# GpSimd takes the multiply by the choice's number for three of four groups of an expert router's tables

### What does this kernel compute?

```python
x = x + _L0_attn_a_ref(_layernorm(x), ...)          # retention
x = x + _L0_ffn_ref(_layernorm(x), Wg, bg, w1, w2)  # experts
x = x + _L0_attn_b_ref(_layernorm(x), ...)          # recurrence
x = x + _L0_ffn_ref(_layernorm(x), Wg, bg, w1, w2)  # experts again

def _moe(x, Wg, bg, w1, w2):                        # E = 8, K = 2, DIM = 256, DFF = 512
    t = x.reshape(-1, D)
    probs = jax.nn.softmax(t @ Wg.T + bg, axis=-1)
    topw, topi = jax.lax.top_k(probs, K)
    topw = topw / jnp.sum(topw, axis=-1, keepdims=True)
    combine = jnp.sum(jax.nn.one_hot(topi, E) * topw[..., None], axis=1)
    ...                                             # per expert: silu(gate) * up, then w2, times combine
```

### Which lines change?

For groups 0, 1 and 2 the multiply that fills `number[:, 1]` moves from VectorE to GpSimd, same operands, shape and type; VectorE keeps the one of group 3. GpSimd waits for the group's tile marks, VectorE for GpSimd before it writes a buffer of tile marks again (group 2 after GpSimd's group 0, group 3 after its group 1). TensorE waits for GpSimd's count in groups 0 to 2, and for a new semaphore in group 3.

```diff
@@ gpsimd
                     pool.tensor_tensor(rstd[:, part], vare[:, part], expo[:, part], ALU.pow).then_inc(ln_rstd, 1)
 
+                pool.wait_ge(casts_ready, 2)
+                for g in range(GROUPS - 1):
+                    pairs = slice(g * PAIRS, (g + 1) * PAIRS)
+                    pool.wait_ge(tiles_marked, g + 1)
+                    pool.tensor_tensor(number[:, 1, pairs, :, :], in_its_tile[:, g % 2, :, :, :],
+                                       count[:, 0:CHOICES].rearrange("p (i two) -> p i two", two=2)[:, pairs, :].unsqueeze(2)
+                                       .to_broadcast([P, PAIRS, NTILES, 2]), ALU.mult).then_inc(choice_numbers, 1)
+
                 pool.wait_ge(route_step, TO_ROW)
@@ tensor
-                    pe.wait_ge(choice_numbers, g + 1)
+                    if g < GROUPS - 1:
+                        pe.wait_ge(choice_numbers, g + 1)
+                    else:
+                        pe.wait_ge(last_choice_numbers, 1)
@@ vector
                     if g >= 2:
                         dve.wait_ge(partition_numbers, g - 1)
+                        dve.wait_ge(choice_numbers, g - 1)
                     dve.tensor_tensor(in_its_tile[:, g % 2, :, :, :], table(NTILES), for_each(tile_of[:], NTILES),
                                       ALU.is_equal).then_inc(tiles_marked, 1)
                     dve.tensor_tensor(at_row[:, pairs, :, :], table(P), for_each(in_tile[:], P), ALU.is_equal) \
                         .then_inc(rows_marked, 1)
-                    dve.wait_ge(tiles_marked, g + 1)
-                    dve.tensor_tensor(number[:, 1, pairs, :, :], in_its_tile[:, g % 2, :, :, :],
-                                      for_each(count[:, 0:CHOICES], NTILES), ALU.mult).then_inc(choice_numbers, 1)
+                    if g == GROUPS - 1:
+
+                        dve.wait_ge(tiles_marked, g + 1)
+                        dve.tensor_tensor(number[:, 1, pairs, :, :], in_its_tile[:, g % 2, :, :, :],
+                                          for_each(count[:, 0:CHOICES], NTILES), ALU.mult).then_inc(last_choice_numbers, 1)
```

More of the change, by code:

```diff
@@ L858, in experts @@
         choice_numbers = sem("choice_numbers")
+        last_choice_numbers = sem("last_choice_numbers")
         choices_in_psum = sem("choices_in_psum")
```

### Where does the old version spend its time?

How to read it: one execution, slowest core, us unless ns; L and a number is a source line. 1 busy time by engine, 2 the same in 40 slices (tenths; PEclk the granted TensorE clock), 3 DMA queues, 4 the chain that set the end, 5 groups by cost and what they waited for, 6 DMA issues and landing times. The chain is left out here.

```text
span 1399.6 us, 34514 instructions
## 1 busy us (share of the span) xinstructions
PE 1153.0 (82%) x13832; PEld 796.4 (57%) x13832; DVE 908.4 (65%) x1889; ACT 617.7 (44%) x1311; POOL 549.5 (39%) x534
## 2 busy tenths in 40 slices
PE   5999999966299999478989999898986547999960
PEld 3566666645188888234555555555554336888850
DVE  4677777656755665568587796877745276665545
ACT  2333333322245555234647466473734233555537
POOL 1233232312167777234150532415231114777740
PEclk9999999987699999699999999999998767999985
DMA  8032222106923333200101011000000095333338
GB/s 312 4 106 87 82 92 92 62 1 220 353 88 106 102 104 102 79 31 2 32 3 32 3 32 32 4 32 3 2 2 2 5 385 156 105 103 102 102 121 312
DMA packets 62282, 125.65 MB, mean 90 GB/s; under 512 B 7600, under 2 KB 43184, under 8 KB 59184
## 3 DMA queue, kind: packets, MB, share of 16 engines
q1 hardware_dynamic: 48496, 86.20, 17.5%
q0 software_dynamic: 13632, 37.24, 8.6%
HBM read 79.63 MB, written 43.78 MB: 88 GB/s over the span
## 5 line engine op out<-in xcount | busy, mean ns | idle before, releaser
L997 POOL DMA_INDIRECT ffn_xs<-xn_rows,ffn_from_row x142 | 138.1, 972 | 132.7 <-DVE ffn_to_row L1367 80.2
L1003 POOL DMA_INDIRECT y_rows<-ffn_ys,ffn_to_row x142 | 140.7, 991 | 52.6 <-issue 33.8
L1152 PE MATMUL ffn_ps_h<-ffn_w_high,ffn_xst 128*128 x568 | 157.1, 398 | 0.4 <-issue 0.3
L1390 DVE TENSOR_TENSOR ffn_act_in<-ffn_silu_g,ffn_ps_h 128x256 f32<-128x256 f32 x142 | 59.9, 422 | 140.3 <-ACT ffn_silu_g L1037 140.3
L1037 ACT ACTIVATE ffn_silu_g<-ffn_ps_h 128x256 f32<-128x256 f32 x142 | 54.5, 384 | 145.9 <-PE ffn_ps_h L1152 145.9
L1172 PE MATMUL ffn_ps_o<-ffn_w,ffn_act_t 128*128 x284 | 118.3, 440 | 0.4 <-DVE ffn_act_t L1395 0.4
L1152 PEld LDWEIGHTS ffn_ps_h<-ffn_w_high,ffn_xst 128*128 128x128 f32 x568 | 98.3, 191 | 20.2 <-issue 1.2
L1737 POOL TENSOR_TENSOR rec_mixed_w<-rec_mixed_w,rec_xnt 128x512 f32<-128x512 f32 x16 | 17.2, 1092 | 209.5 <-DVE rec_mixed_w L2524 209.5
L1152 PE MATMUL ffn_ps_h<-ffn_w_low,ffn_xst 128*128 x284 | 89.4, 396 | 0.0
L548 DVE TENSOR_TENSOR ret_probs<-ret_score,ret_causal 128x2048 f32<-128x2048 f32 x32 | 73.3, 2292 | 21.7 <-PE ret_score L412 21.7
L261 POOL TENSOR_TENSOR ret_roped<-ret_rope_t 128x512 f32<-128x512 f32 x32 | 40.6, 1268 | 106.1 <-DVE ret_rope_t L541 106.1
(11 more groups left out here) (323 smaller groups left out, 2811.0 us busy)
## 6 DMA issues: line engine op xcount, KB each, us to landing
home<-y_rows SPq DMA_DIRECT2D x26, 512.0 KB, 5.0
ffn_w_high<-w_split SPq DMA_DIRECT2D x8, 1024.0 KB, 10.0
ffn_w_low<-w_split SPq DMA_DIRECT2D x8, 1024.0 KB, 10.5
ffn_w<-w_split SPq DMA_DIRECT2D x8, 1024.0 KB, 14.3
ret_w_raw<-in_f_w SPq DMA_DIRECT2D x12, 512.0 KB, 5.8
w_split<-ret_w_high SPq DMA_DIRECT2D x12, 512.0 KB, 2.6
w_split<-ret_w_low SPq DMA_DIRECT2D x12, 512.0 KB, 4.4
xn_rows<-home SPq DMA_DIRECT2D x12, 512.0 KB, 11.0
```

Of the source, the lines that this page charges most:

```text
L997: pool.indirect_dma_start(xs[:, n % UNROLL, :], None, xn_rows[:], bass.IndirectOffsetOnAxis(ap=from_row[:, n:n + 1], axis=0)) \
L1003: pool.indirect_dma_start(y_rows[:], bass.IndirectOffsetOnAxis(ap=to_row[:, m:m + 1], axis=0), ys[:, m % UNROLL, :], None).then_inc(ys_sto ...
L1152: mm = pe.matmul(ps_h[:, u % 2, :], one_pass(xst[:, u % 2, part, k, :]), one_pass(w1[w_part][k][:, bass.ds(e, E_COLUMNS)]), start=(part + ...
L1390: dve.tensor_tensor(act_in[:, u % 2, :], silu_g[:, u % 2, :], ps_h[:, u % 2, FF:2 * FF], ALU.mult) \
```

### How long did it take before?

| | |
|---|---|
| median of 3 | 1396.53 us (1392.89 to 1402.61) |
| profiled execution, its own time | 1401.44 us |
| span of its profile | 1399.6 us |
| mean granted TensorE clock | 0.926 |
| busy: PE (matmul) | 1153.0 us, 82% |
| busy: PE weight load | 796.4 us, 57% |
| busy: DVE (VectorE) | 908.4 us, 65% |
| busy: ACT (ScalarE) | 617.7 us, 44% |
| busy: POOL (GpSimd) | 549.5 us, 39% |

### What did the forecast say?

VectorE was taken to set the pace, with the chain moving to GpSimd and nearly all of the at most 4.0 us gain going. Hold-ups of GpSimd then lost 1 us per layer, 2 us in all: 1398.5 us, range 1391.5 to 1407.5.

### Faster or slower?

Change in run time: +0.72%.

The changed kernel took 1407.76 us (median of 10, 1403.19 to 1411.05) against 1397.15 us for the kernel before in the same comparison (median of 10). The ratio is 1.0072, with a 95% interval of 1.0056 to 1.0088: slower by 7.8 to 12.3 us.

The account below looks back on a forecast made before the run.

Parts of the forecast that it names:

- VectorE bounds the stretch: Routing before the first gather, in both layers: VectorE works without a gap from 361.80 to 371.72 us, 2.47 us per group.
- The gain: Three multiplies at a pitch of 0.66 us leave VectorE: 1.98 us per layer, at most 4.0 us or 0.3%.
- GpSimd's multiply takes 2.42 to 2.81 us: Estimate for each moved multiply of 1136 columns, from GpSimd's f32 operations of 1092 to 1268 ns for 512 columns.
- GpSimd would be held up about 0.4 us per operation: VectorE's dense operations on the same memory delay GpSimd's moved multiplies: 1 us lost per layer, 2 us in all.
- the chain moves to GpSimd: VectorE's last marks wait for their buffer until 367.8; TensorE ends near 372.9 against 373.10, about 0.2 us gained per layer.
- The rival: In the routing, VectorE and GpSimd take turns on SBUF: 5.8 us per layer, 1408 us; slower by over 1% got 0.06.

### Why the time stayed within 1% and the size of the loss was missed

**Main cause.** The change made the kernel slower by 0.7% (1397.15 to 1407.76 us) because, while GpSimd multiplies two tiles in SBUF, a VectorE operation with both inputs in SBUF does not run beside it, and the other way round: one waits until the other is done. VectorE sets the pace of this piece of routing with such operations. So moving a multiply to GpSimd takes 0.66 us off VectorE and puts 1.94 us of GpSimd's time into VectorE's stream. A group goes from 2.46 to 3.69 us, three groups make 3.7 us, and the routing runs twice. This is shown by runs. With VectorE keeping all its multiplies and GpSimd doing the same three into a tile that nobody reads, the kernel took 1410.82 us, ratio 1.0107 (1.0082 to 1.0132). With memsets of 1.59 us in their place, which read nothing, it took 1397.06 us, ratio 0.9999 (0.9984 to 1.0015). With VectorE made to wait for each GpSimd multiply, the multiply took 2.08 us instead of 3.00 and VectorE's tile marks 0.74 instead of 2.63, and a group took only 0.4 us more (4.09 against 3.69).

The Trainium skill states it in "SBUF — State Buffer", section "Who interferes with whom": a VectorE instruction with two SBUF inputs contends with a GpSimd instruction that reads SBUF, but not with one that only writes it. The traces agree on both halves, 0.74 us growing to 2.62 beside the multiplies and staying at 0.74 beside the memsets.

**The forecast and its range.** The prediction was 1398.5 us, a loss of 2 us, with 0.91 on staying within 1%. The time did stay within 1%, but at the edge of the range of 1391.5 to 1407.5 us: the ratio, applied to the 1396.53 us that the prediction started from, gives 1406.6, while the median itself, 1407.76, lies 0.26 us above. The loss was five times the forecast one; the range held it by its width, which was set for differences between executions, and not by the mechanism.

**VectorE bounds the stretch, and it lies on the path to the first gather, twice.** Right. VectorE's gapless 9.92 us became 13.60, and the first gather came 17.52 us after the first marks instead of 13.18 in the first layer, 17.37 instead of 13.82 in the second.

**The gain is at most 0.66 us for each of three multiplies, 4.0 us in all.** Right as a bound. The three multiplies did leave VectorE (21 operations in the stretch instead of 24), but no gain came, since each was replaced by a longer wait.

**GpSimd's multiply takes 2.42 to 2.81 us, by the pace of its f32 operations.** Too long. With VectorE held idle it took 2.08 us, 1.83 ns a column against the 2.13 to 2.48 of the f32 operations of the kernel before, from which it was estimated. This miss alone would have made the forecast too slow.

**GpSimd would be held up about 0.4 us per operation, so 2 us lost in all.** This is the step that failed. The prediction read the 0.4 us from no operation of the trace, and it charged the hold-up to GpSimd alone. In the changed kernel GpSimd's multiply was held up by about 1 us (3.00 us recorded, 2.08 with VectorE idle), and, what matters, VectorE's marks by 1.9 us (2.63 recorded, 0.74 alone). The loss was 7.9 us in the two stretches and 10.6 us between the medians, not 2.

**VectorE's last tile marks wait until GpSimd frees their buffer, so the chain moves to GpSimd.** Wrong as well. GpSimd had freed each buffer before VectorE came to it (the first at 363.49 us, VectorE at about 365.2); with four buffers and no such waits the kernel took 1407.08 us, ratio 1.0057 (1.0028 to 1.0086), like the changed kernel's 1407.76.

**The rival: the two engines can't use SBUF together, 5.8 us per layer, 1408 us.** This was the true mechanism, and its time of 1408 us was met by 1407.76, but by chance. Its sum took 2.6 us for GpSimd's multiply; with the 1.94 us that it adds, 7.9 + 3 x 1.94 = 13.7 us, against the measured 13.60, a loss of 3.7 us per layer and not 5.8. In the first layer the last 16 matmuls ran at a granted clock of 0.50 instead of 1.00 and took 0.81 us longer, of which 0.66 us reached the first gather (4.34 - 3.68). The 2.7 us that the two stretches don't hold made up the rest.

**What could have been read ahead.** The trace of the kernel before shows the exclusion in the recurrence, with other tiles and in f32. From its timelines of VectorE (with an operation of the same form that had no GpSimd operation beside it) and of GpSimd:

```profile
651.15 1.72 DVE L2397 TENSOR_TENSOR rec_w<-rec_w 128x16 f32<-128x16 f32 x1
...
1068.58 0.17 DVE L2397 TENSOR_TENSOR rec_w<-rec_w 128x16 f32<-128x16 f32 x1
```

```profile
650.91 1.93 POOL L1754 TENSOR_TENSOR rec_y_near<-rec_y_near,rec_near 128x768 f32<-128x768 f32 x1
```

An operation on 16 columns takes 1.72 us and ends at 652.87, just after GpSimd's ends at 652.84, where the same operation takes 0.17 us without a neighbour. VectorE's operations that take one of their two tiles from PSUM (here `rec_even` or `rec_odd`) keep their time beside GpSimd, and GpSimd keeps its own of about 1.09 us:

```profile
647.40 0.74 DVE L2524 SCALAR_TENSOR_TENSOR rec_mixed_v<-rec_even,home,rec_sx 128x512 f32<-128x512 f32 x1
647.57 1.10 POOL L1737 TENSOR_TENSOR rec_mixed_w<-rec_mixed_w,rec_xnt 128x512 f32<-128x512 f32 x1 [0.54 <-DVE rec_mixed_w L2524]
648.06 0.74 DVE L2524 SCALAR_TENSOR_TENSOR rec_mixed_v<-rec_odd,home,rec_sx 128x512 f32<-128x512 f32 x1
```

Of the eight that write another tile so, seven run wholly or partly beside a GpSimd operation on two tiles, and all eight stay between 739 and 752 ns.

```profile
L2524 DVE SCALAR_TENSOR_TENSOR rec_mixed_k<-rec_odd,home,rec_sx x8: 739/741/752, 601.6 to 1012.4; 128x512 f32<-128x512 f32 x8
```

The pair at 651 us could have turned a small hold-up of 0.4 us into the full price, and the rival into the forecast. The traces show the exclusion for f32 here and for bf16 in the routing tables, so it isn't a matter of the type, and for operations that share no tile, so it isn't a matter of one tile used by both.

### To carry to other kernels

Before moving a two-input operation from VectorE to GpSimd, look at what VectorE does meanwhile: if its next operations also read two tiles in SBUF, the move doesn't parallelise, and it costs GpSimd's time minus VectorE's on the common path (here 1.94 - 0.66 us, against 1.23 measured per multiply). Work for GpSimd that fitted beside such a stream here was a memset, which reads nothing from SBUF. Placing the multiplies where VectorE is idle would be the other way; no run tried whether that gains. In a trace the sign is an operation recorded far longer than its siblings of the same shape, whose end lies just behind the end of the other engine's.

### What did the runs show of the hardware?

- Between a GpSimd operation on two SBUF tiles and a VectorE operation on two SBUF tiles, the wait for the other engine is inside the recorded duration, on both engines: VectorE 0.74 to 2.63 us, GpSimd 2.08 to 3.00 us. A "busy" figure can therefore hold idle time; VectorE's busy time in the first layer's stretch rose by 3.8 us with three operations fewer.
- GpSimd's multiply of 128x1136 bf16 takes 2.08 us alone, and VectorE's 0.74 us: a factor of 2.8.
- GpSimd memsets of 128x1792 f32 (1.59 us each) beside two-input VectorE operations changed no VectorE duration: the eight tile marks took 743 to 749 ns against 741 to 749 before.
